# DLRM tower: the ramp of the first tile and a half in another order

### What does this kernel compute?

```python
B, FIELDS, D = 1024, 39, 16
x0 = stack([tbl_f[ids[:, f]] for f in range(39)], axis=1)          # (B, 39, 16)
x1 = einsum('bmd,bnd,mno->bod', x0, x0, W0.reshape(39, 39, 128))   # (B, 128, 16)
x2 = einsum('bmd,bnd,mno->bod', x0, x1, W1.reshape(39, 128, 128))
z  = concatenate([x1, x2], axis=1).sum(-1)                         # (B, 256)
h  = relu(concatenate([z, dense_ctx], axis=1) @ W_top1 + b_top1)
h  = relu(h @ W_top2 + b_top2)
y  = h @ W_top3                                                    # (B, 1)
```

### What does the change do?

The near rows of the first chunk now carry all 78 pairs into `acc[0]`, so that this chunk has no squares, no `left_over` and no kept left part; its `x1g` is a copy by ScalarE (`first_x1g`) where VectorE added two parts. The loads of the second chunk wait for products of the first (one on SyncE's list, three on ScalarE's). In the first chunk of each tile after the first, the transfer of the chunk's own near rows (`load_extra`) stands ahead of the second set of turned loads; before, it stood at the start of the list of the tile's second chunk. The last part of W1 and the top weights are loaded after the first tile's fourth chunk, where they stood after the second tile's first and second. Tile 1's rows are repeated one place earlier in VectorE's list, after the selections, and tile 2 looks up 9 fields by matmul (12 before) and the other 3 by indirect DMA. The waits on the left parts count one chunk less.

```diff
@@ -60,7 +60,7 @@
 Z_SLOTS = 2 * STEPS
 
 
-LOOKED_UP = [18, 18, 12, 6, 6, 6, 6, 6]
+LOOKED_UP = [18, 18, 9, 6, 6, 6, 6, 6]
 PICKED_FIRST, PICKED_NEXT = 2, 2
 HOT = max(LOOKED_UP[2:])
 
@@ -78,11 +78,11 @@
 HOT_AT = (0, 3)
 SELECT_AT = [(2, 5)] * PARTS
 NEXT_SELECT_AT = [(0, 3), (1, 2)]
-REPEAT_AT = (3, 0)
+REPEAT_AT = [(2, 5), (3, 0)]
 TURN_AT = [[(2, 1), (2, 2)], [(2, 3), (2, 4)]]
 DIAGONAL_AT = 1
 EARLY_FIELDS = 34
-W1_AT = [(0, 1), (0, 2), (1, 0)]
+W1_AT = [(0, 1), (0, 2), (0, 3)]
 W1_PARTS = [0, 8, 18, 28, FIELDS]
 EARLY_GAP = 2432
 FIRST_BY_ACT = 2
@@ -330,17 +330,19 @@
             def chunk(t, q):
 
                 c = CHUNKS * t + q
-                if c > 1:
+                if c > 1 and q != 1:
                     load_extra(c - 1)
                 if q == 0:
                     sp.wait_ge(s_ready, 4 * (t + 1))
-                wait(sp, z_ready, STEPS * (c - 1))
+                wait(sp, z_ready, 1 if c == 1 else STEPS * (c - 1))
                 for j in range(len(TURNS)):
                     if c or j == 2:
                         load_turned(sp, t, q, 0, j)
                 for shift in SHIFTS[1:]:
                     if c or shift != FIRST_BY_ACT:
                         load_shifted(sp, t, q, shift)
+                if c and q == 0:
+                    load_extra(c)
                 for j in range(len(TURNS)):
                     if c >= CHUNKS or c == j == 0:
                         load_turned(sp, t, q, 1, j)
@@ -369,7 +371,7 @@
                 chunk(t, q)
                 if (t, q) in W1_AT:
                     sum_weights(1 + W1_AT.index((t, q)))
-                if (t, q) == (1, 1):
+                if (t, q) == (0, 3):
                     top_weights()
                 if (t, q) == (0, 3) or t and q == 2 and t + 2 < TILES:
                     next_hot_ids(t + 2)
@@ -485,7 +487,7 @@
             def squares(t, q):
 
                 c = CHUNKS * t + q
-                wait(dve, left_done, c - 1)
+                wait(dve, left_done, c - 2)
                 for g in range(GROUPS):
                     b0 = (q * GROUPS + g) * GROUP
                     x = s_sb[0:PART, t % 2, b0:b0 + GROUP, :].rearrange("r b d -> r (b d)")
@@ -495,7 +497,7 @@
             def keep_x1g(c):
 
                 dve.wait_ge(w0_done, STEPS * (c + 1))
-                dve.wait_ge(left_ready, GROUPS * (c + 1))
+                dve.wait_ge(left_ready, GROUPS * c)
                 wait(dve, g_done, c - 1)
                 nc.vector.tensor_tensor(x1g_sb[:, c % 2, :, :], acc[c % 2][:, :].rearrange("p (g n) -> p g n", g=GROUPS),
                                         left_sb[:, :].rearrange("p (g n) -> p g n", g=GROUPS), ALU.add
@@ -534,15 +536,13 @@
             def chunk(t, q):
 
                 c = CHUNKS * t + q
-                if c >= 2:
+                if c >= 3:
                     keep_x1g(c - 2)
                 near_products(t, q)
                 if c:
                     squares(t, q)
                 for s in range(STEPS):
                     product(t, q, s)
-                    if c == 0 and s == 1:
-                        squares(t, q)
                     if s == DIAGONAL_AT and q % 2:
                         diagonals(c - 1)
                     if (q, s) == ADD_AT and t >= 2:
@@ -556,7 +556,7 @@
                         for k in range(PARTS):
                             if (q, s) == SELECT_AT[k] and selected_by_chunks(t + 1, k):
                                 small_select(t + 1, picked_first(t + 1) + k, wide[k])
-                        if (q, s) == REPEAT_AT:
+                        if (q, s) == REPEAT_AT[t > 0]:
                             repeat(t + 1)
 
             small_setup()
@@ -647,13 +647,18 @@
 
             def keep_sums(c, r0, r1):
 
-                act.wait_ge(left_done, c + 1)
-                wait(act, x1g_ready, c)
-                wait(act, g_done, c)
+                act.wait_ge(left_done, c)
+                act.wait_ge(x1g_ready, c)
+                act.wait_ge(g_done, c)
                 for r in range(r0, r1):
-                    if c:
-                        nc.scalar.copy(kept_samples(c - 1)[:, r], summed(r)).then_inc(g_ready, 1)
+                    nc.scalar.copy(kept_samples(c - 1)[:, r], summed(r)).then_inc(g_ready, 1)
                     keep_left(c, r)
+
+            def first_x1g():
+
+                act.wait_ge(w0_done, STEPS)
+                nc.scalar.copy(x1g_sb[:, 0, :, :], acc[0][:, :].rearrange("p (g n) -> p g n", g=GROUPS)
+                               ).then_inc(x1g_ready, 1)
 
             def keep_z2(t):
 
@@ -677,9 +682,13 @@
             def chunk(t, q):
                 c = CHUNKS * t + q
                 if c + 1 < CHUNKS:
-                    wait(act, z_ready, STEPS * c)
+                    wait(act, z_ready, STEPS * c if c else 3)
                     for j in range(len(TURNS)):
                         load_turned(act, 0, c + 1, 1, j)
+                if c == 0:
+                    return
+                if c == 1:
+                    first_x1g()
                 keep_sums(c, 0, 2)
                 if q == 0 and t >= 2:
                     keep_h1(t - 2)
@@ -741,7 +750,7 @@
                     pe.wait_ge(rows_repeated, 2 * (t + 1) + 1)
                 for n in (2 * half, 2 * half + 1):
                     pe.wait_ge(g_ready, PARTS * (CHUNKS * (t - 1) + 1) + n + 1)
-                    pe.wait_ge(left_ready, PARTS * (CHUNKS * (t - 1) + 2) + n + 1)
+                    pe.wait_ge(left_ready, PARTS * (CHUNKS * (t - 1) + 1) + n + 1)
                     turn_rows(t, n)
 
             def first_near():
@@ -773,14 +782,13 @@
             def left_over(c):
 
                 t, q = divmod(c - 1, CHUNKS)
-                pe.wait_ge(squares_ready, GROUPS * (c + 1))
-                if c:
-                    pe.wait_ge(left_ready, PARTS * c)
-                    wait(pe, g_ready, PARTS * (c - 1))
-                    if q == 1 and t + 1 < TILES:
-                        pe.wait_ge(block_masked, banks_before(t + 2))
-                    if q == 2 and t + 1 < TILES:
-                        pe.wait_ge(s_ready, 4 * (t + 2))
+                pe.wait_ge(squares_ready, GROUPS * c)
+                wait(pe, left_ready, PARTS * (c - 1))
+                wait(pe, g_ready, PARTS * (c - 1))
+                if q == 1 and t + 1 < TILES:
+                    pe.wait_ge(block_masked, banks_before(t + 2))
+                if q == 2 and t + 1 < TILES:
+                    pe.wait_ge(s_ready, 4 * (t + 2))
                 for g in range(GROUPS):
                     part = slice(g * PART, (g + 1) * PART)
                     last = nc.tensor.matmul(wide[g][:, SUMS:SUMS + OUT], squares_sb[part, c % 2, :],
@@ -900,7 +908,7 @@
                 if k == 0:
                     pe.wait_ge(hot_ready, t + 1)
                 pe.wait_ge(g_ready, PARTS * CHUNKS * (t - 1) + k + 1)
-                pe.wait_ge(left_ready, PARTS * (CHUNKS * (t - 1) + 1) + k + 1)
+                pe.wait_ge(left_ready, PARTS * CHUNKS * (t - 1) + k + 1)
                 pick_blocks(t, picked_first(t) + k, wide[k])
 
             def context(half):
@@ -919,10 +927,9 @@
                 c = CHUNKS * t + q
                 for s in range(STEPS):
                     weigh(c, s)
-                    if s == 1:
+                    if s == 1 and c:
                         left_over(c)
-                        if c:
-                            pair_sums(c - 1)
+                        pair_sums(c - 1)
                     if s == 0:
                         if q % 2 == 0:
                             turn_x(t, q)
@@ -1020,7 +1027,7 @@
     none = np.zeros(OUT, np.float32)
     left = np.concatenate([w0[m[:LEFT], m[:LEFT]], np.zeros((PART - LEFT, OUT), np.float32)])
     first_near, first_near_nm = np.zeros((2, 128, OUT), np.float32)
-    for k in range(LEFT, NEAR):
+    for k in range(NEAR):
         a, b = near[k]
         first_near[k] = w0[a, b]
         if a != b:
```

### What does the profiler show before the change?

One profiled execution on the slowest core, in us unless ns is written; L12 is line 12 of the kernel. 1 busy time (PEld: TensorE's weight loads), 2 busy tenths in 40 slices (PEclk: granted clock), 3 DMA queues, 4 the chain that ended last, 5 costly groups with the idle time before them and its releaser, 6 DMA issues.

```text
span 433.5 us, 10439 instructions
## 1 busy us (share of the span) xinstructions
PE 390.9 (90%) x4164; PEld 374.9 (86%) x4164; DVE 281.6 (65%) x548; ACT 141.1 (33%) x350; POOL 238.6 (55%) x238
## 2 busy tenths in 40 slices
PE   0827967949999999999999999999999999989987
PEld 0716967939999999999999999999999999979986
DVE  0766899456976796498748793789387936736111
ACT  3051023312243334333342523252334243322311
POOL 6777777777777777777777777777600000000000
PEclk9968598968999999999999999999999999999999
DMA  5774786389515561567145633564255405540000
GB/s 166 241 171 119 196 212 177 109 214 254 134 27 161 168 203 21 143 168 209 40 120 153 182 106 90 159 171 139 57 176 153 121 20 164 168 133 15 2 2 0
DMA packets 45598, 57.06 MB, mean 132 GB/s; under 512 B 9748, under 2 KB 23375, under 8 KB 45294
## 3 DMA queue, kind: packets, MB, share of 16 engines
q1 hardware_dynamic: 37255, 53.19, 41.1%
q0 software_dynamic: 7488, 1.93, 4.1%
q10 hardware_dynamic: 806, 1.28, 1.1%
HBM read 13.83 MB, written 0.00 MB: 32 GB/s over the span
## 4 chain that ended last, share of the span: by engine, by line
PE 80%; POOL 5%; DMA 4%; issue 3%; DVE 3%; SPq 2%; ACT 2%; ACTq 1%; DVEq 0%
PE acc L767 37%; PE top_ps L827 15%; PE wide L810 7%; POOL rows_sb L390 5%; PE wide L734 4%; PE wide L893 3%; PE top_ps L851 3%; PE wide L786 3%; DMA b_sb<-s_sb 2%; PE xg_ps L797 2%; PE xg_ps L827 2%; PE top_ps L841 2%; PE top_ps L842 1%; DVE z_sb L514 1%; SPq L287 1%
## 5 line engine op out<-in xcount | busy, mean ns | idle before, releaser
L390 POOL DMA_INDIRECT rows_sb<-in_tbl,ids_sb x234 | 238.4, 1019 | 73.2 <-issue 71.0
L767 PE MATMUL acc<-w_sb,z_sb 128*128 128x128 f32 (+1 forms) x1536 | 203.8, 282 | 7.5 <-issue 6.1
L767 PEld LDWEIGHTS acc<-w_sb,z_sb 128*128 128x128 f32 (+1 forms) x1536 | 189.1, 197 | 10.6 <-issue 6.5
L655 ACT COPY g_sb<-wide 128x320 f32<-128x320 f32 x124 | 90.0, 733 | 193.6 <-PE wide L810 183.2
L514 DVE TENSOR_TENSOR z_sb<-b_sb,a_sb 117x512 f32<-117x512 f32 x192 | 125.0, 689 | 20.5 <-DMA b_sb<-s_sb 11.3
L827 PE MATMUL top_ps<-g_sb,w_sb 128*128 128x128 f32 x546 | 72.7, 278 | 1.7 <-ACT y_sb L675 1.7
L827 PEld LDWEIGHTS top_ps<-g_sb,w_sb 128*128 128x128 f32 x546 | 66.0, 192 | 2.9 <-ACT y_sb L675 1.8
L500 DVE TENSOR_TENSOR x1g_sb<-acc,left_sb 128x512 f32<-128x512 f32 x32 | 22.0, 688 | 56.6 <-PE acc L767 56.6
L646 ACT COPY left_sb<-wide 128x128 f32<-128x128 f32 x128 | 41.5, 327 | 14.0 <-PE wide L786 14.0
L492 DVE TENSOR_TENSOR squares_sb<-s_sb 32x128 f32<-32x128 f32 x128 | 36.0, 281 | 3.0
L810 PE MATMUL wide<-xd_sb,x1g_sb 32*128 32x80 f32 x1024 | 34.0, 270 | 2.2 <-DVE x1g_sb L500 2.2
(11 more groups left out here) (90 smaller groups left out, 252.8 us busy)
## 6 DMA issues: line engine op xcount, KB each, us to landing
b_sb<-s_sb SPq DMA_DIRECT2D x95, 234.0 KB
a_sb<-s_sb SPq DMA_DIRECT2D x179, 78.0 KB
z_sb<-near_sb SPq DMA_DIRECT2D x31, 132.0 KB
rows_sb<-in_tbl,ids_sb POOLq DMA_INDIRECT x234, 4.8
small_ids_sb<-in_small_ids SPq DMA_DIRECT2D x2, 1152.0 KB, 7.4
hot_ids_sb<-in_hot_ids SPq DMA_DIRECT2D x5, 384.0 KB
w_sb<-in_w SPq DMA_DIRECT2D x2, 640.0 KB
wt_sb<-in_wt SPq DMA_DIRECT2D x2, 512.0 KB
```

Source lines behind the costliest of these rows:

```text
L390: nc.gpsimd.indirect_dma_start(rows_sb[:, u, f * DIM:(f + 1) * DIM], None, tables[f], bass.IndirectOffsetOnAxis(ap=ids_sb[:, t, f:f + 1], ...
L655: nc.scalar.copy(kept_samples(c - 1)[:, r], summed(r)).then_inc(g_ready, 1)
L767: last = nc.tensor.matmul(acc[c % 2][:, g * OUT:(g + 1) * OUT], z_sb[rows, slot, g * 128:(g + 1) * 128], w0_sb[rows, s, :], start=(c > 0 a ...
```

### How fast was the old version?

| what | value |
|---|---|
| time, median of 3 (lowest to highest) | 437.38 us (436.8 to 437.87) |
| the profiled execution's own time, and its span | 435.56 us, 433.5 us |
| TensorE matmul busy | 390.9 us (90%) |
| VectorE / ScalarE / GpSimd busy | 281.6 us (65%) / 141.1 us (33%) / 238.6 us (55%) |
| mean granted TensorE clock | 0.961 |

### What happened to the run time?

Run time went down by 1.3%.

| | before | after |
|---|---|---|
| time, median of 3 (lowest to highest) | 437.38 us (436.8 to 437.87) | 431.47 us (431.38 to 432.28) |
| profiled execution's own time, span | 435.56 us, 433.5 us | 431.47 us, 429.5 us |
| VectorE's first step of the fourth chunk | 70.34 us | 72.10 us |
| first load of tile 1 issued | 78.76 us | 79.12 us |
| near rows of tile 1's first chunk issued | 86.64 us | 84.05 us |

The ratio is 0.9871, with a 95% interval of 0.9844 to 0.9898: 5.9 us were won where 11.2 were forecast, and 431.47 us lies just above the range of 421.5 to 430.5 us.

The account below looks back on a forecast made before the run. The prediction took time as TensorE's dense start at tile 1 plus that work, with VectorE's list setting the pace up to about 78 us. Savings of 3.4 + 0.5 + 5.0 + 1.5 + 0.8 = 11.2 us gave 426.2 us, range 421.5 to 430.5.

Parts of the forecast that it names:

- 3.9 us were forecast for them: First chunks up to tile 1's turn: 3.4 us off VectorE's list plus 0.5 us from the earlier repeat.
- the long wait ahead of tile 1: TensorE's 6.12 us idle before tile 1's first step: near rows issued some 3 us earlier, no weights ahead; 5.0 us go.
- the slow steps after the wait: Tile 1's first step took 2.05 us against 0.89 later; without the idle time, 1.5 us go for it and the next.
- 2.3 with the saved pick: TensorE from tile 1's first step: 1.5 us for steps no longer slow, plus 0.8 us for one bank less to pick.
- the 3.4 us of VectorE's list: VectorE, first chunk: 1.5 us of a shifted-copy wait and squares (1.22 us) go; the sum (0.68 us) moves to ScalarE.
- 0.5 us for the earlier repeat: Tile 1's turn waits 2.15 us for repeated rows; repeating earlier gives about 0.5 us, as banks ScalarE empties also limit it.
- one bank less to pick: TensorE's look-up picks: one bank less saves 0.83 us.
- the premise of the whole sum: TensorE is nearly always busy from tile 1 on, so time is its dense work's start plus that work.
- 7.3 us for the rest: Tile 1 on TensorE: 5.0 us of long wait, 1.5 us of slow steps, 0.8 us for one bank less to pick.
- The feared case: Weights queued ahead of tile 1's loads hold up those and the near rows by some 12 us: 438.5 us; slower, chance 0.04.

### Why was the prediction half right?

**The main cause of the gain.** Two parts of the change make it: the rearranged loads ahead of tile 1 (its near rows sent earlier, the weights out of their way), and one selection less for tile 2. On the kernel before, with only these two and the old first chunks, the time was 430.92 us (ratio 0.9859, 0.9814 to 0.9905); the whole change has 0.9871 (0.9844 to 0.9898). So the new first chunks are worth -0.5 us, give or take 2.3 us (an estimate from the two intervals), where 3.9 us were forecast for them. The loads alone gave 434.1 us (ratio 0.9908, 0.9874 to 0.9943), some 4 us of the gain. The selection's share is not resolved by time; it rests on the traces below.

**Right: the long wait ahead of tile 1.** The prediction said that TensorE's idle 6.12 us before tile 1's first step was the transfer of near rows, held up by a part of W1, and that 5.0 us would go. The wait fell to 0.81 us and the step moved from 93.71 to 88.54 us. With the near rows' transfer alone put back in its old place, tile 1's first load to its first step took 11.39 us, against 9.42 with the change and 14.95 before; so, by difference between single traces, the weights' move is worth 3.6 us of it and the order 2.0.

**Right in mechanism, but not banked: the slow steps after the wait.** The prediction counted 1.5 us because steps after a long idle time are slow. The first step took 1.13 us instead of 2.05, and the granted clock over 93 to 100 us went from 0.50, the level of 1.2 GHz, to 1.00, that of 2.4 GHz. The Trainium skill ("TensorE: Matmul & The Clock Gate", section "What's actually happening") says that the throttled state is the default and that activity releases it; the trace agrees, since the slow stretch followed the 6 us of idling and is gone with them. But from this step to the turn of tile 2's rows it was 30.58 us, and 31.11 before: 0.5 us less, where the prediction counted 2.3 with the saved pick. New waits of 0.73 and 1.70 us on TensorE in the next 11 us, for a sum of VectorE's and for near rows issued 4 us ahead, and the work of VectorE described below took the rest.

**Wrong: the 3.4 us of VectorE's list.** This is the step that failed. The prediction took what the first chunks' list loses (squares 1.22 us, the sum 0.68 us, 1.5 us of a wait) off the time at which tile 1 begins. Tile 1's first load went out at 79.12 us, against 78.76 before. What was to go did go: squares, sum, and 1.68 us of the wait. But VectorE got 3.40 us of new waits up to its fourth chunk (2.06, 0.54 and 0.80 us), and 1.04 us of copies that the earlier repeat put ahead of it; it began that chunk at 72.10 us, 70.34 before.

The waits came in this way. The second chunk's loads, held back, were issued about 3 us later, and behind them 640 KB of W1 1.76 us later (48.46 against 46.70). These weights landed 8.9 us after their issue, and the near rows of the second chunk, issued at 49.80 us, stood behind them: TensorE waited 5.52 us for them, ran the chunk's first 16 matmuls in 3.75 us instead of 2.02 and came late with the pick that VectorE needed. With that part of W1 loaded right behind the first part, at 24.6 us, TensorE's step followed the near rows' issue after 4.2 us instead of 8.7. The Trainium skill ("DMA: Bandwidth & Descriptors", section "Queues, rings and completion order") says that each DMA engine takes a ring's descriptors in order; 8.7 us behind the weights against 4.2 us without them agrees with that. The three new waits of VectorE were gone too, its fourth chunk began at 69.68 us, and tile 1's first load went out at 76.90 us, 1.1 to 2.1 us earlier than in the four traces with the old first chunks. So a saving was there, and the weights kept it back. Releasing the held loads alone also brought VectorE to its fourth chunk 1.8 us earlier (70.30 us) and tile 1's rows to their turn at 73.24 us, not 75.00. But TensorE then ran at a granted clock of 0.65 over 72 to 80 us, where it was 1.00 with the whole change, and the first load went out at 78.87 us, only 0.25 us earlier.

**Wrong: 0.5 us for the earlier repeat.** TensorE's wait at the turn fell from 2.15 to 1.11 us, but the turn came at 75.00 us, where it had come at 73.76. The copies now stand ahead of the second chunk's sum in VectorE's list, and ScalarE can empty the banks that the turn needs only after that sum: the wait changed its name. No run has the earlier repeat alone.

**Mis-sized: one bank less to pick.** It was counted at TensorE's 0.83 us. By itself it was not resolved from nothing (435.58 us beside 436.85, ratio 0.9968 with 1.0 inside the interval). With the new loads it counts for more. From tile 1's first step to the turn of tile 2's rows it was 34.62 us with the new loads and 12 fields, and 29.7 to 31.1 us in the five traces with the weights moved and 9 fields; the last layers began at 415.33 us with the loads alone and at 411.36 us with the loads and 9 fields. Its price was in VectorE, at 2.0 us for a selection, plus the clock that TensorE lost while it waited there (0.87 over 110 to 120 us). In the kernel before, TensorE was busy through those 10 us and did not wait for VectorE. So the premise of the whole sum, that TensorE is dense from tile 1 on and an earlier start is an earlier end, held only in part: with the loads alone tile 1's first step came 5.6 us earlier (88.10 against 93.71) and the turn of tile 2's rows 2.1 us (122.72 against 124.82).

**Summed up.** The forecast was 3.9 us for the first chunks and 7.3 us for the rest. The first brought nothing that the runs resolve; the rest brought about 6 us. The feared case, the weights in one heap holding up tile 1's loads, did not come: the first load of tile 1 led to VectorE's first step after 4.06 us, 4.03 before.

What stays open is why single traces with the same order of work differ in the first chunks. With the old ones VectorE's fourth chunk began at 69.37 to 70.51 us in four traces. With the new ones and the weights in their place it began at 72.10 and 72.62 us in two, but tile 1's first load went out at 79.12 and 81.40 us. Against that, 69.68 us for the fourth chunk with the weights out of the way is clear, and 76.90 us for the first load rests on one trace. No run has the new first chunks alone.

### What carries over to other kernels?

Work taken out of a full list gains only until the next transfer that the list waits for; when loads are held back for a first chunk, look at what then stands between them and the next chunk's small, urgent transfers. Put big weights where nothing urgent is issued within their landing time behind them. And when a stretch is made to start earlier, look for the engine that had slack there only because the stretch was late: its work in that stretch becomes the price.

### What did the hardware show besides?

After the last pair sums TensorE idles 1.54 us in the kernel before and in the kernel after alike, and then runs 78 matmuls of the last layers. They took 8.95 us before, and 10.57 us after. The chain of the kernel after:

```profile
409.96 0.25 ACT y_sb L680
410.21 1.13 ACT g_sb L724 x2
411.35 0.14 issue
411.48 10.57 PE xg_ps L835 x78
```

The granted clock over the 5 us from the start of the pause was 0.70 after (409.94 to 414.94 us) and 1.00 before (415.60 to 420.60 us), with dense work ahead of the pause in both. In three of the eight traces of this study the 78 matmuls took 10.5 us or more, in five 8.95: the same pause costs 1.6 us or nothing. So the spans of the two profiles differ by 4.0 us, while the last layers begin 5.64 us earlier.
